# Graph network kernel: regrouped batches, conditional loads, one-hots by twos and bounded scatters in the sum stages

## The edit

- In the five passes that are not of kind edge, a round of the sum stage takes eight batches of the front and two of the back (batches 296 to 369), in place of ten that follow each other.
- The load of a batch is conditional on a flag, computed at the start, that says whether any block uses the batch. SyncE loads ten flags into registers each round.
- Two one-hots are made by one VectorE instruction of 128x2048 elements, in buffers of their own.
- The scatters of all passes have a bound on the row number; rows at or past it (those of the unused half) are not written.
- The first load of selector data of a pass waits for the sums of the pass before.

```diff
+FRONT = 8
+BACK = RING - FRONT
...
+        def in_round(i, c):
+
+            return i * FRONT + c if c < FRONT else PAIRS * FRONT + i * BACK + (c - FRONT)
...
                 def load_messages(i):
+                    if kind != "edge":
+                        is_used = []
+                        for at, n in ((0, FRONT), (FRONT, BACK)):
+                            sp.load(used_regs[at:at + n], batch_used[d][0:1, ds(in_round(i, at), n)])
+                            is_used += [sp.snap(r, min_val=0, max_val=1) for r in used_regs[at:at + n]]
                     for c in range(RING):
                         wait_past(sp, s_sum, i * RING + (c - RING + 1 + (q * BATCHES if not isinstance(i, int) else 0)))
                         sp.sem_inc(s_sp_turn, 1)
                         if kind != "edge":
-                            sp.dma_start(msg[c].rearrange("p k f -> p (k f)").unsqueeze(1), unit_v[:, ds(i * RING + c, 1), :])\
-                                .then_inc(s_gath[c], 16)
+                            sp.dma_start(msg[c].rearrange("p k f -> p (k f)").unsqueeze(1), unit_v[:, ds(in_round(i, c), 1), :],
+                                         cond=is_used[c]).then_inc(s_gath[c], 16)
...
                     wait_past(sp, s_sel, q * BATCHES)
+                    wait_past(sp, s_sum, q * BATCHES)
...
                             unit_dram, bass.IndirectOffsetOnAxis(ap=goal[1 - d][:, t:t + 1], axis=0),
-                            msg[c].rearrange("p k f -> p (k f)"), None).then_inc(s_store[c], 16)
+                            msg[c].rearrange("p k f -> p (k f)"), None, bounds_check=U - 1, oob_is_err=False).then_inc(s_store[c], 16)
...
                             z_dram, bass.IndirectOffsetOnAxis(ap=goal[1 - d][:, t:t + 1], axis=0),
-                            z_row[c].bitcast(I32), None).then_inc(s_store[c], 16)
+                            z_row[c].bitcast(I32), None, bounds_check=U - 1, oob_is_err=False).then_inc(s_store[c], 16)
...
-                for t in range(BATCHES + LAG):
+                for i in range(PAIRS if kind != "edge" else 0):
+                    for at, n in ((0, FRONT), (FRONT, BACK)):
+                        t = in_round(i, at)
+                        its_block = load_blocks(pool, sum_regs[0:n], batch_block[d][0:1, t:t + n])
+                        for k in range(n):
+                            add_sum(i * RING + at + k, its_block[k])
+                for t in range(BATCHES + LAG if kind == "edge" else 0):
...
-                                m = pe.matmul(sum_bank(c), onehot[c % GB][:, :, k], msg[c][:, k, :], start=k == 0, stop=k == K - 1)
+                                m = pe.matmul(sum_bank(c), onehot_pairs[c // 2][:, c % 2, :, k], msg[c][:, k, :], start=k == 0, stop=k == K - 1)
...
+                step(v.tensor_scalar(chosen[:, :], batch_no[:, :], stop[:, 0:1], None, ALU.is_ge))
+                product()
+                step(v.tensor_scalar(batch_used[o][:, :], bank[7][0:1, 0:BATCHES], float(NB), None, ALU.is_lt))
...
+                def pair_onehots(o):
+
+                    t = in_round(o // RING, o % RING)
+                    wait_past(dve, s_sum, o + (q * BATCHES - (RING - 2)))
+                    v.tensor_tensor(onehot_pairs[o % RING // 2], lane_mk.unsqueeze(1).to_broadcast([P, 2, P, K]),
+                                    slot_part[d][:, t:t + 2, :].unsqueeze(2).to_broadcast([P, 2, P, K]), ALU.is_equal).then_inc(s_oh, 2)
...
+                else:
+                    for t in range(0, BATCHES + 2, 2):
+                        if t < BATCHES:
+                            pair_onehots(t)
+                        if t >= 2:
+                            reduce_pair(t - 2)
```

More of the change, by code:

```diff
@@ L143, in gnn_program @@
         batch_block = [sb(f"batch_block{k}", [1, BATCHES], I32) for k in range(2)]
+        batch_used = [sb(f"batch_used{k}", [1, BATCHES], I32) for k in range(2)]
         slot_part = [sb(f"slot_part{k}", [128, BATCHES, K], BF16) for k in range(2)]
@@ L222, in gnn_program @@
         onehot = [s.rearrange("p (m k) -> p m k", k=K) for s in SEL]
+        onehot_pairs = [WORK[:, k * T * K:(k + 1) * T * K].bitcast(BF16).rearrange("p (a m k) -> p a m k", a=2, k=K)
+                        for k in range(GB)]
         z_row = [H[:, j * ZROW:(j + 1) * ZROW] for j in range(RING)]
@@ L285, in gnn_program @@
         s_taken = sem("sums_taken")
+        s_known = sem("used_batches_known")
         s_var, s_std = sem("variance_ready"), sem("deviation_ready")
@@ L401, in _ @@
             load_rows(2)
+            sp.wait_ge(s_known, 2)
+            used_regs = [sp.alloc_register(f"batch_used{k}") for k in range(RING)]
             for q, (d, kind) in enumerate(PASSES):
@@ L839, in _ @@
                 product(bank[7][0:1, 0:BATCHES], ones[0:NB, 0:1], begun[:, :])
+                product(bank[7][0:1, 0:BATCHES], ones[0:NB, 0:1], chosen[:, :])
             product(bank[1][0:NB, 0:NB], first[SRC][:, :], ident[0:NB, 0:NB], True)
@@ L1091, in _ @@
                 step(v.tensor_scalar(batch_block[o][:, :], bank[7][0:1, 0:BATCHES], -1.0, None, ALU.add))
+                step(v.tensor_scalar(chosen[:, :], batch_no[:, :], stop[:, 0:1], None, ALU.is_ge))
+                product()
+                step(v.tensor_scalar(batch_used[o][:, :], bank[7][0:1, 0:BATCHES], float(NB), None, ALU.is_lt))
+                v.sem_inc(s_known, 1)
             product()
@@ L1325, in take_low, with take_onehot @@
                     v.tensor_tensor(z_low[t % GB], rest[t % GB], z_middle[t % GB], ALU.subtract).then_inc(s_low, 1)
[L1327 to L1340, removed]
+                def take_onehot(o):
+                    dve.wait_ge(s_mcopied, o + 1)
+                    wait_past(dve, s_sum, o + (q * BATCHES - (GB - 1)))
+                    equal(onehot[o % GB], lane_mk, slot_part[d][:, o, :]).then_inc(s_oh, 1)
+                def pair_onehots(o):
[3 more added lines that the diff above has]
+                                    slot_part[d][:, t:t + 2, :].unsqueeze(2).to_broadcast([P, 2, P, K]), ALU.is_equal).then_inc(s_oh, 2)
+                if kind == "edge":
+                    for t in range(BATCHES + 1):
+                        if t < BATCHES:
+                            take_rest(t)
+                        if t >= 1:
+                            take_onehot(t - 1)
+                        if t < BATCHES:
+                            take_low(t)
+                else:
+                    for t in range(0, BATCHES + 2, 2):
+                        if t < BATCHES:
+                            pair_onehots(t)
+                        if t >= 2:
+                            reduce_pair(t - 2)
                 dve.wait_ge(s_added, (q + 1) * BATCHES)
```

## The program it belongs to

```python
h = relu(x[src] + edge_attr);          agg = segment_sum(h, dst)          # layer 0
for _ in range(2):                                                        # layer 1, degrees as weights
    x = segment_sum(w[:, None] * x[dst], src)
agg = segment_sum(x[src], dst);        h = relu(agg @ w_rel + x @ w_root + b)     # layer 2, twice
agg = segment_sum(adj[:, None] * (x @ w)[src], dst);   relu(agg + b)      # layer 3
```

## The kernel as it stood

| | |
|---|---|
| time, median of 3 | 8390.58 us (8381.19 to 8407.97) |
| profiled execution | 8441.68 us, span 8439.9 us |
| PE busy | 77% |
| DVE busy | 83% |
| ACT busy | 55% |
| POOL busy | 62% |
| DMA moved | 2097.87 MB, mean 249 GB/s |

### Its profile

The page is one execution under the profiler, slowest core; times in us unless marked ns, Lnnn a source line. Parts: engine busy times, 40 slices in busy tenths (PEclk is TensorE's granted clock), DMA queues, the critical chain, the costliest instruction groups (busy, mean ns, idle before and its releaser), DMA issues. The chain is left out here.

```text
span 8439.9 us, 220514 instructions
## 1 busy us (share of the span) xinstructions
PE 6467.8 (77%) x65965; PEld 5328.7 (63%) x65965; DVE 6965.8 (83%) x11424; ACT 4616.7 (55%) x13918; POOL 5230.6 (62%) x6131
## 2 busy tenths in 40 slices
PE   8889899899965657996668666856687668677777
PEld 8766666666655557995557455745576557666666
DVE  6666666667657778999989988998896889799996
ACT  0166666666656665446970596059605970499900
POOL 0177777777765555334775676657654766388863
PEclk9955555656555555556789878977897789655597
DMA  9578887883349996444999899969995999466695
GB/s 362 101 209 218 217 212 210 209 209 92 92 118 288 289 291 190 122 122 164 338 336 357 288 336 338 356 247 334 340 356 203 335 336 355 146 230 232 226 348 189
DMA packets 1102379, 2097.87 MB, mean 249 GB/s; under 512 B 392650, under 2 KB 570826, under 8 KB 1101610
## 3 DMA queue, kind: packets, MB, share of 16 engines
q1 hardware_dynamic: 774326, 1166.49, 46.2%
q0 software_dynamic: 224928, 663.45, 20.7%
q10 hardware_dynamic: 102612, 261.44, 9.5%
HBM read 1162.29 MB, written 928.60 MB: 248 GB/s over the span
## 5 line engine op out<-in xcount | busy, mean ns | idle before, releaser
L519 POOL DMA_INDIRECT messages_in_parts<-WORK,goal x1850 | 1996.5, 1079 | 727.1 <-issue 407.9
L495 POOL DMA_INDIRECT edge_rows<-WORK x1664 | 1604.6, 964 | 869.6 <-issue 472.1
L1247 DVE TENSOR_TENSOR WORK<-WORK,psum 128x1024 bf16<-128x1024 uint8 x1480 | 1694.3, 1213 | 181.2 <-DMA WORK<-parts_by_slot 161.7
L950 PE MATMUL psum<-BIG,WORK 128*128 x11840 | 1249.9, 266 | 757.5 <-DVE WORK L1247 698.6
L704 ACT CAST WORK<-psum 128x432 bf16<-128x432 f32 (+1 forms) x4440 | 1737.5, 558 | 154.7 <-PE psum L950 146.0
L544 POOL TENSOR_TENSOR BIG<-BIG,WORK 128x48 f32 x2220 | 1195.0, 538 | 987.1 <-ACT WORK L720 390.0
L950 PEld LDWEIGHTS psum<-BIG,WORK 128*128 128x128 bf16 x11840 | 953.5, 116 | 1053.6 <-issue 1048.9
L1044 DVE TENSOR_TENSOR WORK<-lane_k,slot_part 128x1024 bf16<-128x1024 bf16 x2220 | 1548.6, 729 | 3.9 <-PE psum L950 3.9
L978 PE MATMUL psum<-WORK 128*128 128x144 bf16 x14800 | 1259.5, 235 | 328.5 <-DVE WORK L1044 270.1
L978 PEld LDWEIGHTS psum<-WORK 128*128 128x128 bf16 x14800 | 1099.0, 147 | 489.3 <-issue 385.9
L956 PE MATMUL psum<-BIG,WORK 128*128 x17760 | 929.8, 213 | 337.2 <-DVE WORK L1249 295.2
(11 more groups left out here) (183 smaller groups left out, 9820.3 us busy)
## 6 DMA issues: line engine op xcount, KB each, us to landing
WORK<-messages_in_parts SPq DMA_DIRECT2D x1850, 288.0 KB, 4.6
WORK<-parts_by_slot SPq DMA_DIRECT2D x444, 640.0 KB
messages_in_parts<-BIG ACTq DMA_DIRECT2D x37, 2880.0 KB
WORK<-blocks_by_edge SPq DMA_DIRECT2D x416, 256.0 KB
edge_rows<-BIG ACTq DMA_DIRECT2D x1, 76960.0 KB, 247.8
BIG<-edge_rows SPq DMA_DIRECT2D x74, 1040.0 KB
BIG<-whole_messages SPq DMA_DIRECT2D x370, 193.5 KB, 2.4
whole_messages<-BIG ACTq DMA_DIRECT2D x37, 1920.0 KB
```

What stands on the lines that cost most here:

```text
L495: pool.indirect_dma_start(rows_dram, bass.IndirectOffsetOnAxis(ap=at_stage[g][:, j:j + 1], axis=0), row_buf[g][:, j, :], None).then_inc(s_ ...
L519: pool.indirect_dma_start(unit_dram, bass.IndirectOffsetOnAxis(ap=goal[1 - d][:, t:t + 1], axis=0), msg[c].rearrange("p k f -> p (k f)"), ...
L950: m = pe.matmul(o, select[c % GB][:, k, :], V3[:, ds(b * W3, W3)], start=True, stop=True)
L1247: m = v.tensor_tensor(SEL[c % GB], part_of_batch, here_p.to_broadcast([128, T * K]), ALU.is_equal)
```

## Timing with the edit

Slower: a run takes 2.2% more time than it did.

The kernel became slower: 8580.18 us median (8556.58 to 8586.86, 8 runs) against 8391.43 (8381.19 to 8412.54, 8 runs), ratio 1.0215 with a 95% interval of 1.02 to 1.0231. The profiled execution after has a span of 8584.2 us.

A forecast was written before the change was run, and what follows sets the result against it. The prediction took VectorE, with DMA also at its limit, to bound the sum stages and GpSimd's issue the plain scatter stages. From 8391 us it took 83 for the sum stages and 17 for the drains: 8290 us, range 8140 to 8420.

The forecast's parts named there:

- a saving of 83 us in the sum stages: Sum stages of five passes: 0.09 us saved on each of 925 pairs of batches, 83 us in all.
- What set the pace of the sum stage before: Sum stage before the change: VectorE sets 1.66 us per two batches, two one-hots covering 1.37 us, the reduction the rest.
- The price of the new instruction: Sum stage: one VectorE one-hot instruction of twice 1024 elements should take 1.2 us where two take 1.37.
- that gives 1.54 us a pair: Sum stage: two batches with the merged one-hot and fewer loads take 1.54 us, taken as 1.57.
- The wait of the reduction for TensorE: Sum stage: both halves come at once, sixteen matmuls need 1.35 us, the reduction may wait; 1.57 us taken over 1.54.
- The two parts need each other: Sum stage: VectorE and DMA (356 GB/s) both at their limit, so merged one-hots need fewer loads, some 80% of queue load.
- No gain in the plain scatter stages from fewer bytes: Plain scatter stages: GpSimd issues one scatter per 1.265 us, DMA does not set the pace, so nothing expected.
- The way to a slower kernel that was named: Scatters: bound comparison adds 0.15 us each on GpSimd, 220 us over 1480, ending at 8510 us; chance of slower 0.20.
- up to 150 us: Scatter stages: if the scatter instruction shortens, VectorE's 1.15 us bounds it, worth up to 150 us more over 1480 scatters.
- The drain in front of each sum stage: Between scatter and sum stage: with fewer bytes the drain loses a few us each, about 17 us in all.

## Looking back

### Why the prediction was wrong

The forecast was 8290 us, from a saving of 83 us in the sum stages and 17 us in front of them. Measured were 8580 us, outside the range. The main cause: in the sum stages the wider one-hot holds up GpSimd's adds, and VectorE then waits for them, so that two batches take 1.84 us in place of 1.66. The five sum stages took 1707 us in place of 1535. With the one-hots by twos, but every load made, in the old order and without a bound, they took 1750 us and the kernel was 3.1% slower.

- *What set the pace of the sum stage before* was read rightly: VectorE, busy without a gap at 1.66 us a pair. The price of the new instruction was right as well: 1.2 us forecast, 1.217 measured.
- *The step that failed* was the time of a pair in the sum stage, "that gives 1.54 us a pair", taken as 1.57. It went from VectorE and TensorE alone and left out GpSimd, whose two adds a pair depend on VectorE's instruction boundaries. Two adds passed at the ends of two one-hots. With one one-hot in place of two, one add is stretched to 1.05 us, the other runs beside the reduction, the reduction has to wait for the long one, and the loop is 1.84 us. With every second add left out, and the loads of empty batches left out in the program in place of the flags, a pair took 1.50 us. The trace of before already showed the sign of it: adds of 0.44 to 0.56 us that ended just after a one-hot did.
- *The figure of 1.54* does not follow from its own terms either: 1.66 us with 1.2 in place of 1.37 is 1.49 us, and 1.50 was measured once both limits were away. *The wait of the reduction for TensorE*, for which 0.03 us a pair was added, did not come.
- *A second cost was not in the sum at all*: SyncE's own instructions. A condition makes an issue 0.1 us longer, and from the last load of a round of ten batches to the first of the next it takes 2.26 us where it took 1.04, so a round takes SyncE 9.0 us where VectorE needed 8.3. With the one-hots made singly and the flags kept, a sum stage took 332 us for this reason; with the flags gone too, 307 us. Undoing either part alone leaves the other limit in force: a stage takes 341 us with both, 332 with the flags and single one-hots, and about 350 with the pairs and no flags. Of these 350 some 9 belong to slow register loads of GpSimd, which the changed kernel did not have.
- *"The two parts need each other", as DMA stands at its limit*: the loads at 356 GB/s were not what VectorE waited for. With a fifth of them left out and single one-hots the stage stayed at 307 us. Whether a pair at 1.50 us would need the relief was not tried with all loads in place, but it likely would: at 1.50 us and with a fifth of the loads left out DMA was busy for 0.95 of its time, at 314 GB/s, and all loads would ask for an estimated 393 GB/s (two batches of 288 KB in 1.50 us).
- *No gain in the plain scatter stages from fewer bytes* was right, GpSimd's issue set them: 467 to 472 us before, 472 after. The way to a slower kernel that was named, a comparison with the bound that lengthens each scatter by 0.15 us, was not what made it slower: it lengthens one by 0.012 us, a few us in all. The gain of "up to 150 us" from a shorter scatter did not come; from 1.265 to 1.15 us over 1480 scatters it would have been 170.
- *The drain in front of each sum stage* was to give 17 us in all, more than 3 a stage, and grew by 0.8 us each, from 5.8 to 6.6. Two things work against each other there. Without the bound but with the flags it was 7.3 to 7.6 us, so fewer bytes to drain gave 0.8 us a stage; with the bound and without the flags it was 5.1 us, so the flags cost 1.5.
- *The edge pass was left out of the sum.* There the scatter stage went from 749 to 710 us, and taking the bound off again gave 761: of all parts of the change the one that paid. Why it paid is open.

### What to carry to other kernels

Before merging instructions of an engine to save their fixed cost, look at which instructions of another engine end just after them in the timeline. Here those passed only at the boundaries, and the merge halved the boundaries. When a loop is moved to a slow path of the issuing engine (flags loaded into registers, a condition on each transfer), sum that engine's records over a round and compare with the round of the bottleneck; it may wait for nothing and still be late. And when undoing one part brings back only a little, look for a second limit close under the first before giving up the first cause.

### What the runs showed of the hardware

- An add of 128x48 f32 on GpSimd, 0.29 us by itself, took 1.05 to 1.26 us when it began during VectorE's bf16 comparison with both inputs in SBUF, and ended 0.15 us after it. VectorE's comparison took 1.22 us with an add beside it, and 1.215 in the few cases with none. Beside a VectorE reduction that reads PSUM the add took its 0.29 us.
- On SyncE a load of two or eight flags from SBUF into registers took 0.47 to 0.54 us, and the register work of a conditional transfer 0.15 us against 0.05 for a plain one. A transfer whose condition is false still takes SyncE 0.52 us, two thirds of the 0.78 of one that is made. The Trainium skill, page "DMA: Bandwidth & Descriptors", section "Latency and other measured facts", puts the floor of such a load at about 600 ns; the records here are below that.
- Leaving rows out of a scatter did not shorten it on GpSimd: 0.972 us with the bound, which took a third off the bytes that the scatters wrote, and 0.960 without.
